# In-projection by one matmul with the depthwise convolution on VectorE, matmuls grouped by array shape, norms of sequence 0 on VectorE, loads by first use

**Profiler page.** One profiled execution on the slowest core, in us unless ns is written; L12 is line 12 of the kernel. 1 busy time (PEld: TensorE's weight loads), 2 busy tenths in 40 slices (PEclk: granted clock), 3 DMA queues, 4 the chain that ended last, 5 costly groups with the idle time before them and its releaser, 6 DMA issues. The chain is left out here.

```text
span 201.1 us, 7261 instructions; the slowest of 8 cores (192.5 to 201.1 us)
## 1 busy us (share of the span) xinstructions
PE 166.4 (83%) x3120; PEld 129.3 (64%) x3120; DVE 126.5 (63%) x202; ACT 125.0 (62%) x290; POOL 95.3 (47%) x89
## 2 busy tenths in 40 slices
PE   7039999999997798977945988593999898999991
PEld 7038777787664566663523777352477786999991
DVE  0062077878896999999507479998689662033004
ACT  2000984999996999976029898795837111483440
POOL 4020000358399768992059977999926131001102
PEclk9756988999999999995896699969699999999998
DMA  5960022240046100399973303030000000000001
GB/s 86 259 193 0 0 85 61 64 121 3 5 142 180 57 7 3 91 267 296 209 197 105 108 3 108 7 104 3 3 7 0 0 3 0 0 0 3 26 0 29
DMA packets 12834, 14.25 MB, mean 71 GB/s; under 512 B 1721, under 2 KB 11770, under 8 KB 12546
## 3 DMA queue, kind: packets, MB, share of 16 engines
q1 hardware_dynamic: 12802, 13.78, 25.6%
HBM read 12.27 MB, written 1.25 MB: 67 GB/s over the span
## 5 line engine op out<-in xcount | busy, mean ns | idle before, releaser
L529 POOL TENSOR_TENSOR prod<-prod,c_rep 128x1024 f32<-128x1024 f32 (+1 forms) x38 | 74.9, 1986 | 34.7 <-DVE prod L884 33.8
L884 DVE TENSOR_TENSOR_SCAN prod<-decays,dbu 128x1024 f32<-128x1024 f32 (+1 forms) x32 | 63.1, 2005 | 14.1 <-ACT decays L669 7.9
L669 ACT ACTIVATE decays<-delta_rep,a_rep 128x256 f32<-128x256 f32 (+1 forms) x152 | 56.7, 452 | 20.6 <-DMA delta_rep<-delta_rows 10.1
L945 PE MATMUL dbu<-b_on_diagonals,du_t 64*32 64x128 f32 x2048 | 40.7, 287 | 14.0 <-DVE prod L884 9.7
L945 PEld LDWEIGHTS dbu<-b_on_diagonals,du_t 64*32 64x32 f32 x2048 | 30.2, 110 | 25.0 <-DVE prod L884 14.0
L465 POOL TENSOR_TENSOR rstd<-var_eps,minus_half 128x1 f32<-128x1 f32 (+1 forms) x14 | 8.5, 611 | 48.0 <-DVE var_eps L718 48.0
L554 ACT ACT_TABLE_LOAD x18 | 23.1, 1283 | 1.0 <-PEq L1136 0.7
L962 PE MATMUL y<-prod,fold 128*32 128x256 f32 (+1 forms) x320 | 19.5, 395 | 1.1 <-POOL prod L529 1.1
L1039 PE MATMUL bank<-xn_t,tap_t 128*128 128x256 f32 x64 | 17.9, 443 | 0.2 <-DVE b_on_diagonals L797 0.2
L962 PEld LDWEIGHTS y<-prod,fold 128*32 128x32 f32 x320 | 10.2, 126 | 9.5 <-issue 5.4
L1039 PEld LDWEIGHTS bank<-xn_t,tap_t 128*128 128x128 f32 x64 | 14.1, 227 | 3.3 <-issue 0.5
(11 more groups left out here) (125 smaller groups left out, 223.0 us busy)
## 6 DMA issues: line engine op xcount, KB each, us to landing
delta_rep<-delta_rows SPq DMA_DIRECT2D x36, 128.0 KB, 2.8
c_rep<-c_rows SPq DMA_DIRECT2D x16, 128.0 KB, 6.0
h_t<-in_h_t_dram SPq DMA_DIRECT2D x2, 1024.0 KB, 10.8
tap_t<-in_taps_dram SPq DMA_DIRECT2D x2, 512.0 KB, 6.5
w_t<-in_w_t_dram SPq DMA_DIRECT2D x3, 256.0 KB, 5.8
delta_rows<-delta SPq DMA_DIRECT2D x3, 256.0 KB, 2.2
x_tok<-in_x_dram SPq DMA_DIRECT2D x2, 128.0 KB, 4.7
prod<-in_in_t_dram SPq DMA_DIRECT2D x2, 128.0 KB, 4.1
```

Of the source, the lines that this page charges most:

```text
L529: nc.gpsimd.tensor_tensor(state(u), state(u), CR[:, s, d, :, l:l + n], ALU.mult).then_inc(pool_prod_ready, 1)
L669: i_ = act_fn(decays(u)[:, n * k:n * (k + 1)], delta_, ACT.Exp, scale=AR[:, NR * q + r, k:k + 1])
L884: nc.vector.tensor_tensor_scan(h_, a_, b_, 0.0, ALU.mult, ALU.add).then_inc(scan_done, 1)
L945: i_ = mm(o, DUT[rows, q, g, DW * r:DW * (r + 1)], DG[rows, d, g, j:NS // 2:NJ, :], start=True, stop=True)
```

**Timings so far.**

| | before |
|---|---|
| time, median of 2 runs | 208.25 us (205.25 and 211.25) |
| time of the profiled execution | 202.88 us |
| span of the profiled core (core 3) | 201.1 us (cores: 192.5 to 201.1) |
| PE busy / weight loads | 166.4 / 129.3 us |
| VectorE (DVE) busy | 126.5 us |
| ScalarE (ACT) busy | 125.0 us, 23.1 of it in 18 table loads |
| GpSimd (POOL) busy | 95.3 us |
| mean granted TensorE clock, by core | 0.903 to 0.954 |

**Task.**

```python
def _mamba(x, ...):                                   # D_INNER 256, D_STATE 16, DT_RANK 8, D_CONV 4
    xi, z = jnp.split(x @ in_w.T, 2, axis=-1)
    xc = lax.conv_general_dilated(jnp.swapaxes(xi, 1, 2), conv_w, (1,), [(D_CONV - 1, 0)], feature_group_count=D_INNER)
    u = jnp.swapaxes(jax.nn.silu(xc + conv_b[None, :, None]), 1, 2)
    x_dbl = u @ xproj_w.T                             # dt (8), B (16), C (16)
    delta = jax.nn.softplus(dt @ dt_w.T + dt_b)
    dA = jnp.exp(delta * A);  dBu = delta * Bm * u
    h = dA * h + dBu;  y = sum_n(h * C) + u * Dp      # scan over the 256 tokens
    return y * jax.nn.silu(z) @ out_w.T

# block: forward and backward mamba (+ x), concatenated, @ proj_w.T + proj_b, layer norm * ln_w + ln_b
x = x + _layernorm(block(_layernorm(x)))
h = silu(lin(_layernorm(x), w1)) * lin(_layernorm(x), w2)
x = x + _layernorm(lin(gelu(lin(gelu(lin(h, h1)), h2)), w3))      # 128 -> 512 -> 512 -> 512 -> 128
```

**Patch.** The in-projection is one matmul for each tile (`in` in place of `conv`), and VectorE applies the taps, which lie as columns (`convolve`: one tensor_scalar and three scalar_tensor_tensor on 128x256, one after the other, for each of the 8 tiles). ScalarE's silu then reads SBUF. The matmuls of B (`bt`), of delta*u (`dut`) and of u*Dp in `sums` are split into groups of 32 columns of the array, the shape of `dbu` and of the fold of the states; those of `xd` and `dt` and the one that adds proj_b use all 128 rows and columns, with zeros as padding. `RELAXED` is empty: the norms of `b0` run on VectorE. The loads are in another order, and all five lists of steps are new. Cut to its core:

```diff
-RELAXED = ("b0",)
+RELAXED = ()
...
-    "pe": steps("f0:xT f1:xT f0:conv0 f0:conv1 f1:conv1 f1:conv0 f0:xd0 f0:bt0 f0:dt0 f0:dt1 we f0:conv2 f0:dut0 "
-                 "f0:rep_delta dbu0 dbu1 f0:conv3 dbu2 f0:bt1 f0:xd1 f0:dut1 dbu3 f0:dt2 f0:dt3 f1:conv2 f1:conv3 "
-                 "f1:xd0 f0:z0 f0:z1 dbu4 sums0 dbu5 f0:dut2 dbu6 f1:dt0 f1:dt1 dbu7 dbu8 dbu9 f1:xd1 dbu10 f0:dut3 "
...
-                 "dbu17 f1:bt1 sums3 dbu18 f1:dut2 f1:z0 dbu19 f1:z1 dbu20 f1:dut3 dbu21 dbu22 sums4 dbu23 dbu24 dbu25 "
-                 "b0:combine dbu26 dbu27 sums5 dbu28 f1:z2 f1:z3 dbu29 dbu30 dbu31 sums6 dbu32 dbu33 dbu34 dbu35 sums7 "
-                 "dbu36 b1:combine dbu37 dbu38 sums8 b0:xT dbu39 b0:a2 b0:a3 b0:a0 b0:b2 b0:a1 b0:b1 b0:b3 b0:b0 "
-                 "b2:early sums9 b0:h1_2 b2:combine b0:h1_1 b0:h1_0 b0:h1_3 b1:xT b2:xT b0:h2_3 b0:h2_0 b0:h2_2 b0:h2_1 "
...
-    "dve": steps("f1:stats f0:stats f1:aggr f0:aggr f0:var f1:var f0:norm f1:norm tap0 tap1 p12 tap2 tap3 f0:diag0 "
-                  "f0:large0 f0:series0 f0:select0 a_neg f0:delta0 f0:du0 f0:mark0 f0:series1 d_diag we f0:large1 fold "
-                  "f0:select1 f0:delta1 f0:du1 f0:mark1 scan0 scan1 f0:diag1 scan2 scan3 f0:series2 f0:select2 "
...
-    "sp": steps("c00 cl00 rep_direct dstore01 rep1 affine c01 dstore02 rep2 cl01 c10 rep3 c11 dstore10 rep4 ffn cl10 "
...
+    "pe": steps("taps f0:xT f0:in0 f0:in1 f0:in2 f0:in3 f0:z1 f0:xd0 f0:z0 we f0:dt0 f0:bt1 f0:dt1 f0:xd1 f0:bt0 "
+                 "f0:dut0 f0:rep_delta dbu0 dbu1 f0:dut1 f1:xT f0:dt3 dbu2 f0:dt2 dbu3 f1:in2 f1:in3 f1:in1 dbu4 f1:in0 "
+                 "sums0 dbu5 f0:dut2 f1:xd1 f0:dut3 f1:xd0 dbu6 dbu7 f1:dt1 f1:dt0 f1:dt3 dbu8 f1:dt2 f0:z2 dbu9 dbu10 "
+                 "dbu11 dbu12 sums1 dbu13 f1:z0 f1:z1 f0:z3 dbu14 f1:dut0 dbu15 sums2 f1:bt0 f1:bt1 f1:dut1 dbu16 dbu17 "
+                 "sums3 dbu18 dbu19 b0:combine dbu20 f1:dut2 dbu21 dbu22 sums4 dbu23 dbu24 f1:z3 dbu25 f1:dut3 dbu26 "
...
+                 "dbu33 dbu34 b0:a3 sums7 dbu35 dbu36 b1:combine b0:h1_3 b0:h1_2 dbu37 dbu38 sums8 dbu39 b0:h1_1 "
+                 "b0:h1_0 b2:early sums9 b0:h2_1 b2:combine b0:h2_0 b0:h2_2 b1:xT b0:h2_3 b1:a3 b1:a2 b1:a0 b1:a1 b2:xT "
+                 "b0:w3 b1:b3 b1:b2 b1:b0 b1:b1 b2:a1 b2:a2 b2:b2 b2:a0 b2:b3 b2:b0 b2:a3 b1:h1_2 b1:h1_3 b2:b1 b1:h1_0 "
...
+    "act": steps("f0:xT tables_exp a_exp tables_silu f0:silu_u0 f0:silu_u1 f0:xd0 f0:silu_z1 f0:silu_z0 f0:silu_u2 "
+                  "f0:silu_u3 f0:abs0 tables_exp f0:exp0 f0:square0 f0:relu0 f0:abs1 f0:ln0 f0:exp1 f0:relu1 f0:square1 "
+                  "f0:xd1 f0:dut0 f0:ln1 decay0 decay1 decay2 decay3 f0:abs3 f0:dut1 f0:abs2 f0:exp2 f1:xT f0:relu2 "
+                  "f0:square2 f0:relu3 f0:large2 f0:ln2 decay4 decay5 decay6 tables_silu f1:silu_u3 f1:silu_u2 "
...
+                  "f0:silu_z3 f1:dut0 f1:silu_z1 f1:silu_z0 tables_exp f1:ln2 decay16 decay17 f1:dut1 decay18 decay19 "
+                  "decay20 decay21 decay22 f1:dut2 decay23 decay24 decay25 decay26 decay27 tables_silu f1:silu_z2 "
+                  "f1:silu_z3 f1:dut3 tables_exp decay28 decay29 decay30 decay31 decay32 b0:xT tables_silu b0:silu1 "
+                  "b0:silu0 tables_exp decay33 decay34 decay35 tables_silu b0:silu3 b0:silu2 tables_exp decay36 decay37 "
...
+    "dve": steps("fold f0:stats f0:aggr f0:var f0:norm d_diag tap_cols f0:conv0 f0:conv1 f0:conv2 f0:conv3 p12 we "
+                  "a_neg f1:stats f1:aggr f1:var f0:diag1 f0:series0 f0:large0 f0:select0 f0:delta0 f0:large1 f0:du0 "
+                  "f0:series1 f0:mark0 f0:diag0 f0:select1 f0:delta1 f1:norm f0:du1 scan0 f0:mark1 scan1 scan2 scan3 "
+                  "f0:series2 f1:conv2 f0:select2 f1:conv3 f0:delta2 f1:conv1 f1:conv0 scan4 scan5 scan6 scan7 scan8 "
+                  "scan9 scan10 f1:series0 gate0 scan11 f1:select0 scan12 f1:delta0 scan13 gate1 scan14 scan15 "
+                  "f1:series2 f1:diag0 f1:select2 gate2 f1:delta2 scan16 scan17 gate3 f1:diag1 scan18 scan19 b0:stats_a "
+                  "scan20 b0:aggr_a scan21 b0:var_a scan22 b0:centre scan23 scan24 b0:affine scan25 b0:stats_b scan26 "
+                  "b0:aggr_b gate4 b0:var_b scan27 b0:norm_b scan28 b0:res_b gate5 b0:stats_c b0:aggr_c b0:var_c scan29 "
...
+    "sp": steps("c00 cl00 rep_direct dstore01 c01 rep1 affine dstore02 rep2 cl01 c11 c10 cl10 rep3 dstore10 rep4 ffn "
...
             load(XT[:, 0, :, :], x_seq[0], x_in[0])
-            for d in range(2):
-                load(n_in[:, d, :], w["in_t"][:, d, 0:DI], w_taps[d])
-                load(tapT[:, d, :, :].rearrange("p k c -> p (k c)"),
-                     w["taps"][:, d, :].to_broadcast([128, TAPS * DI]), w_taps[d])
-                if d == 0:
-                    load(cols[:, :], w["columns"], w_cols)
-                    load(XT[:, 1, :, :], x_seq[1], x_in[1])
-                    load(AR[:, :, :], w["a_log"], w_alog)
-                    load(xpT[:, :, :], w["xproj_t"], w_front)
-                    load(dtT[:, :, :], w["dt_t"], w_front)
-            load(zT[:, :, :].rearrange("p (d t) c -> p d (t c)", d=2), w["in_t"][:, :, DI:2 * DI], w_front)
+            load(n_in[:, 0, :], w["in_t"][:, 0, 0:DI], w_in[0])
+            load(tap_rows[:, :], w["taps"].rearrange("a d (k c) -> (a d k) c", k=TAPS), w_taps)
+            load(cols[:, :], w["columns"], w_cols)
+            sp.wait_ge(padded, 2)
+            load(xpT[:, :, 0:RANK + 2 * NS], w["xproj_t"], w_front)
+            load(dtT[0:RANK, :, :], w["dt_t"], w_front)
+            load(AR[:, :, :], w["a_log"], w_alog)
+            load(n_in[:, 1, :], w["in_t"][:, 1, 0:DI], w_in[1])
+            load(XT[:, 1, :, :], x_seq[1], x_in[1])
+            load(zT[:, :, :].rearrange("p (d t) c -> p d (t c)", d=2), w["in_t"][:, :, DI:2 * DI], w_z)
             load(n_out, w["out_w"], w_comb)
             load(PT, w["proj_t"], w_comb)
...
-                    made(f"{st}:conv{n}")
+                    done(act, "dve", f"{st}:conv{n}")
                     act.wait_ge(w_cols, 16)
-                    act_fn(U[:, s, n, :], psum(f"{st}:conv{n}"), ACT.Silu, bias=cb[:, n:n + 1]).then_inc(sem_, 1)
+                    act_fn(U[:, s, n, :], U[:, s, n, :], ACT.Silu, bias=cb[:, n:n + 1]).then_inc(sem_, 1)
                 elif kind == "silu_z":
...
+            def convolve(step):
+
+                st, s, n = step[:2], int(step[1]), int(step[-1])
+                d, t = n // DT, n % DT
+                done(dve, "pe", filled(f"{st}:in{n}"))
+                done(dve, "dve", "tap_cols")
+                x_, u_ = psum(f"{st}:in{n}"), U[:, s, n, :]
+                nc.vector.tensor_scalar(u_, x_, tap_cols[:, t, d, TAPS - 1:TAPS], None, ALU.mult).then_inc(conv_part, 1)
+                for k in range(TAPS - 2, -1, -1):
+                    late = TAPS - 1 - k
+                    to, of = (slice(late, L), slice(0, L - late)) if d == 0 else (slice(0, L - late), slice(late, L))
+                    dve.wait_ge(conv_part, (TAPS - 1) * convolutions.index(step) + late)
+                    i_ = nc.vector.scalar_tensor_tensor(u_[:, to], x_[:, of], tap_cols[:, t, d, k:k + 1], u_[:, to],
+                                                        ALU.mult, ALU.add)
+                    i_.then_inc(conv_part if k else counts("dve", step), 1)
+
...
-                        mm(o[:, C * i:C * (i + 1)], XNT[:, s, PAD + 128 * t:PAD + 128 * (t + 1)], P12[:, :],
-                           start=(i == 0), stop=False)
-                        mm(o[:, C * i:C * (i + 1)], ones[:, :], pbrow[:, :], start=False, stop=False)
+                        mm(o[:, C * i:C * (i + 1)], XNT[:, s, tok], P12[:, :], start=(i == 0), stop=False)
+                        mm(o[:, C * i:C * (i + 1)], ident[:, :], pb[:, :], start=False, stop=False)
...
-                mm(Y[:, 0, 0:n], DD[:, q, :], U[:, s, q, l:l + n], start=True, stop=False)
+                for r in range(NR):
+                    c = slice(DW * r, DW * (r + 1))
+                    mm(Y[c, 0, 0:n], DD[:, q, c], U[:, s, q, l:l + n], start=True, stop=False)
...
-                    for h in range(2):
-                        rows = slice(RANK + NS // 2 * h, RANK + NS // 2 * (h + 1))
-                        for g in range(NG):
-                            for t in range(DT):
-                                i_ = mm(o[GT * h:GT * (h + 1), NS // 2 * g:NS // 2 * (g + 1)],
-                                        U[:, s, DT * n + t, GT * g:GT * (g + 1)], xpT[:, DT * n + t, rows],
+                    for g in range(NG):
+                        for t in range(DT):
+                            for i in range(128 // DW):
+                                b = RANK + NS // 2 * (DW * i // GT)
+                                i_ = mm(o[DW * i:DW * (i + 1), NS // 2 * g:NS // 2 * (g + 1)],
+                                        U[:, s, DT * n + t, GT * g + DW * i % GT:][:, 0:DW], xpT[:, DT * n + t, b:b + NS // 2],
                                         start=(t == 0), stop=(t == DT - 1))
```

(97 more changed lines are left out.)

6 lines of the change are left out of this document (2 added, 4 removed), and 57 rows, old and new, of the table ORDER.

**Predicted.** It took VectorE during the scans, then TensorE with the FFN behind them, as the bounds. Start -1, scans +1.5 and tail -9 sum to -8.5 us from about 204: 195.5 us, range 188 to 204.

**Outcome.** Run time went down by 6.8%.

| | before | after |
|---|---|---|
| time, median | 207.15 us (10 runs) | 191.55 us (12 runs) |
| ratio, 95% interval | | 0.932 (0.927 to 0.937) |
| time of the profiled execution | 202.88 us | 191.55 us |
| span of its slowest core | 201.1 us | 189.8 us |
| PE / VectorE / ScalarE / GpSimd busy | 166.4 / 126.5 / 125.0 / 95.3 us | 149.5 / 146.3 / 123.6 / 93.1 us |

A forecast was written before the change was run, and what follows sets the result against it.

The forecast's parts named there:

- the start: Up to the first scan: TensorE's 8.66 us of folded convolution falls to about 2; first scan at about 35 us against 36.05, 1 us gained.
- the tail: Behind the last scan: early norms let 32 or more FFN records run before the last scans, 6 us, perhaps 3 more; 9 us less.
- the scans: First to last scan: VectorE gets 7 plus 4 us of work, 8 to 10 us of idle time fills, last scan 1 to 2 us later.
- Convolution on VectorE: Taps applied on VectorE: four 128x256 operations of about 0.42 us for each tile, 1.7 us a tile.
- Three table loads fewer ahead of the first decays: ScalarE at the start: three table loads fewer lie ahead of the first decays; no separate size given.
- The wait behind the FFN weights: VectorE's idle time in the scans, partly waits for transfers: one C load now goes ahead of these weights; no separate size.
- the reason given: For the tail: sequence 0's norms took 30 us because ScalarE and GpSimd served them between scan steps; on VectorE they end early enough.
- Array shapes: TensorE in the scans: it changes array shape less often, helping fill 8 to 10 us of VectorE idle time; no separate size.

**Why the time fell further than forecast, and which steps missed.**

The forecast was 195.5 us (188 to 204); measured were 191.55 us, ratio 0.932 (0.927 to 0.937), about 14 us less than before. The main causes are two. The first scan starts 7.6 us earlier (27.2 against 34.8 us, medians over the cores), mainly because VectorE's list no longer begins with a wait for sequence 1's x; and the start is kept because no folded convolution matmuls of sequence 1 stand among the scan units. And the part behind the last scan is 7.8 us shorter (37.0 against 44.8), because the first two FFN stages of sequence 0 run on TensorE among the last scan units. The scans in between take 3.5 us longer (122.2 against 118.7). The time lies inside the range by its width and by misses that offset each other: the start brought 6.6 us more than forecast, the tail 1.2 less, and the scans cost 2 more. The spans of the two profiled executions differ by 11.2 us (median over the cores); the other 2 to 3 of the 14 us are not placed.

- **The start, forecast 1 us, measured 7.6: the step that failed.** The estimate set the matmuls saved against VectorE's new convolution work and left out what came ahead: on the slowest core VectorE was idle for 8.71 us until x had landed, since its list began with the statistics of sequence 1, loaded behind 512 KB of broadcast taps. In the changed kernel that wait is 0.97 us, and the first statistics start 5.6 us earlier (2.9 against 8.5, medians). The remaining 2.0 us lie near the forecast 1, but not for its reason: with the array shapes of before put back alone, the first scan came 2.4 us later. With sequence 1 put first again, behind such a load, the first scan started 8.3 us later and the ratio rose to 0.961.
- **But that order is not a gain by itself.** The kernel before with sequence 0 first started its scans 4.7 us earlier and ended later, ratio 1.011: the 8.86 us block of sequence 1's folded convolution matmuls stood between two scan units, and VectorE waited 7.29 us for it. With the convolution folded back into the changed kernel, one run took 200.60 us, and the first scan started 9.3 us later. That second list, which runs all four folded tiles of sequence 0 before it goes on, overstates what the fold costs: the first of these two kernels has the fold as well and started its scans at 30.1 us. What the one matmul for each tile gives is that an early start lasts: four tiles take TensorE 2.1 us in place of 8.9 to 9.6 in these two kernels. How much the smaller taps add (8 KB in place of 1 MB) was not tried by itself.
- **TensorE's clock.** In the kernel before, on core 3, TensorE was idle for 8.1 us until 13.3 us, and the granted clock had a mean of 0.59 from 10 to 20 us: part of the stretch at 1.2 GHz and part at 2.4. With the convolution folded back it was 0.66, with 5.87 us of idle. In the changed kernel it was 1.00 there on core 2, and 0.82 to 1.00 over the cores. The price was small: the first 8 records of the folded convolution took 3.0 us at 1.2 GHz and the other 24 took 5.3 us at 2.4, so all 32 at the higher level would have taken about 7 us in place of 8.7 (an estimate from these two). The Trainium skill, in "TensorE: Matmul & The Clock Gate", Part 1, says that the throttled state is the default and that activity releases it; by that rule, the trace agrees.
- **Convolution on VectorE, forecast 1.7 us a tile, measured 2.00** (0.48 for the first operation, 1.52 for three): 16 us for the 8 tiles instead of 13.6. The direction was right and the size 0.3 us short for each tile.
- **Three table loads fewer ahead of the first decays: wrong.** There are four before and four after. Two of them moved from 21.2 and 22.7 us to 7.06 and 8.62, where ScalarE has little else to do.
- **The scans, forecast to be filled by 8 to 10 us of VectorE's idle time, with the last scan 1 to 2 us later.** Idle time was filled, but less: between 80 and 120 us VectorE was busy for 34.0 us in place of 28.1, so 5.9 us there, and 6.9 over all scans (10.4 us more work, medians over the cores, in 3.5 us more time). The last scan came 3.2 us earlier (149.6 against 152.8, medians), since the start was 7.6 us earlier. The wait behind the FFN weights, which a load moved ahead of them was to shorten, stayed: 9.2 us against 10.1 in the waits of ScalarE's decays.
- **The tail, forecast 9 us, measured 7.8: right in kind.** With the gate matmuls and first hidden layer back behind the scans, the tail grew by 10.1 us and the ratio rose to 0.960. The 48 records themselves take 11.3 us, 0.24 each, where the forecast moved 32 at 0.17: the price was a mean over smaller work as well. But the reason given was wrong: the norms of sequence 0 are not quicker on VectorE. They took 34.1 us between the scan steps from first statistics to last normalisation (96.8 to 131.0), against 31.1 on ScalarE and GpSimd (119.9 to 151.0). They end 20 us earlier because they begin 23 us earlier: the combination stands behind unit 19 in place of 25, and everything starts sooner. With the FFN late, the norms on ScalarE and GpSimd again gave shorter scans than those on VectorE, 115.2 against 119.9 us, in one execution each; the ratios, 0.9525 (0.945 to 0.960) and 0.960 (0.955 to 0.965), are not told apart. Whether the old norms, begun as early, would have let the FFN in and left VectorE freer wasn't tried.
- **Array shapes.** The forecast gave them a share of the idle time filled in the scans. With the old shapes the ratio was 0.9365 (0.925 to 0.948), not told apart from 0.932, and the scans were no longer (121.6 us). What the shapes gave showed at the start instead: with the old ones the first scan came at 29.6 us, not 27.2, as one direction's matmuls of B took 1.83 us in 32 records of 64 columns, against 0.72 us in 64 records of 32, and VectorE waited 0.71 us for the first direction and 1.64 us for the second. The Trainium skill says in "TensorEngine Tiling (Array Packing)", Key Properties, that changing the tiling mode drains the engine; that agrees with the trace of before, where the weight loads pause for 0.65 us between the 128x128 matmul of u*Dp and the 32-column sums of one tile, against 0.23 us after. Ten such places, 4 us at most (10 times 0.42), lie among scans in which TensorE has idle time, and the ratio does not show them.

**What to carry to other kernels.**

Look at what the first instruction of each engine waits for before costing the work behind it: here 6.0 to 9.1 us of each core's span were spent waiting for an operand of the other sequence. Time won at the start is only kept if nothing that hid there has to run between the steps of the loop; check where the displaced work goes on the engine that feeds the loop. And with a tail bound by one engine, look for independent work of that tail that could run in the loop's gaps; what makes it ready, and when that begins, counts for more than which engine does it.

**What the runs showed of the hardware that was not expected.**

A 14 KB load of columns, issued right behind a 512 KB broadcast load, kept VectorE idle until 10.97 us with the broadcast (5.18 us of waiting); in the changed kernel, behind 8 KB of taps, the same wait was 0.32 us, until 5.61 us. The Trainium skill says in "DMA: Bandwidth & Descriptors", Queues, rings and completion order, that each DMA engine takes a queue's descriptors in ring order; the two waits agree with it.

Four dependent VectorE operations on 128x256 with an operand in PSUM took 2.00 us, 0.48 for the first and about 0.51 for each of the three behind it, where a scalar_tensor_tensor of 128x256 with its operands in SBUF takes 0.42 us in the same traces. The operand's place and the dependence on the operation before differ together here, so which of them costs the 0.09 us is open.

The matmuls that make B of one direction took 0.72 us as 64 records on groups of 32 columns, and 1.83 us as 32 records on groups of 64, both at a granted clock of 1.00: twice the records in less than half the time. In the first form consecutive matmuls go to different groups of columns, in the second to the same, so the width of the group and the order were changed together, and which of them brings it is open.
